# Output sums written over the pointwise result's plane and stored from there

### What is the reference?

```python
# x: (16, 512, 64, 64) float32
x = x + _L0_conv_ref(_gn(x), bases)     # attention over 64 bases, 3 rounds, then reconstruction
x = x + _L1_conv_ref(_gn(x), ...)       # the block below
# _L1_conv_ref:
h = depthwise3x3(x) + dw_b
h = relu(_bn(h, ...)); h = _prune(h, 4.0)
h = pointwise1x1(h) + pw_b
h = relu(_bn(h, ...)); h = _prune(h, 0.001)   # a channel whose maximum is below the threshold becomes 0
```

### What was edited?

The sum is written to `res` instead of `feat`, and stored from `res`. The rest of the diff is the waits that this needs. A result of plane u > 0 waits for the store of its own part of plane u-1 (before: for that part's sum). The next image's halves wait for the sums that last read their memory (before: for all stores of the plane). The first high halves of the next image's attention, which lie in the same memory as `res`, wait for the stores of plane 3.

```diff
-        y_out = [sem(f"y_out{u}", PARTS, 16) for u in range(T)]
+        y_out = [sem(f"y_out{h}", T, 16) for h in range(PARTS)]
...
                         sp.wait_ge(y_ok, nth(y_ok, b, PARTS * u + h + 1))
-                        sp.dma_start(ov[b, u, :, px], feat[:, u, px]).then_inc(y_out[u], 16)
+                        sp.dma_start(ov[b, u, :, px], res[:, px]).then_inc(y_out[h], 16)
...
             def lo_a(batch, t):
                 pool.wait_ge(a_hi, nth(a_hi, batch, 2 * t + 2))
+                if batch > 0 and t < T - 1:
+                    pool.wait_ge(y_ok, nth(y_ok, batch - 1, PARTS * t + 6))
...
                 if b_free is not None and t < T - 1:
-                    act.wait_ge(y_out[t], nth(y_out[t], b_free, PARTS))
+                    act.wait_ge(y_ok, nth(y_ok, b_free, PARTS * t + 2 * (h + 1)))
...
                 act.wait_ge(pw_ok, nth(pw_ok, b, n + 1))
-                if u > 0 and j % (NC // PARTS) == 0:
-                    act.wait_ge(y_ok, nth(y_ok, b, PARTS * (u - 1) + 1 + j // (NC // PARTS)))
+                if u > 0:
+                    act.wait_ge(y_out[j], nth(y_out[j], b, u))
...
                     act.wait_ge(att_ok, nth(att_ok, b, n + 1))
+                    if n == 0 and b > 0:
+                        for h in range(PARTS):
+                            act.wait_ge(y_out[h], nth(y_out[h], b, 0))
...
             def low_a(batch, t):
                 dve.wait_ge(a_hi, nth(a_hi, batch, 2 * t + 2))
+                if batch > 0 and t < T - 1:
+                    dve.wait_ge(y_ok, nth(y_ok, batch - 1, PARTS * (t + 1)))
...
-                    dve.scalar_tensor_tensor(feat[:, u, px], res[:, px], mask2, feat[:, u, px],
+                    dve.scalar_tensor_tensor(res[:, px], res[:, px], mask2, feat[:, u, px],
                                              ALU.mult, ALU.add).then_inc(y_ok, 1)
```

More of the change, by code:

```diff
@@ L488, in _ @@
                 body(b, b == B - 1)
-            for u in range(T):
-                sp.wait_ge(y_out[u], nth(y_out[u], B, 0))
+            for h in range(PARTS):
+                sp.wait_ge(y_out[h], nth(y_out[h], B, 0))
         @block.gpsimd
```

### Where does the old version spend its time?

One profiled execution on the slowest core, in us unless ns is written; L12 is line 12 of the kernel. 1 busy time (PEld: TensorE's weight loads), 2 busy tenths in 40 slices (PEclk: granted clock), 3 DMA queues, 4 the chain that ended last, 5 costly groups with the idle time before them and its releaser, 6 DMA issues.

```text
span 692.7 us, 16720 instructions; the slowest of 8 cores (687.6 to 692.7 us)
## 1 busy us (share of the span) xinstructions
PE 591.6 (85%) x7273; PEld 336.5 (49%) x7273; DVE 454.6 (66%) x692; ACT 364.9 (53%) x521; POOL 190.9 (28%) x134
## 2 busy tenths in 40 slices
PE   0344979989889999899967979899979999999993
PEld 0313864847444445344434774748444444444441
DVE  4789683626459999874668775445459999812333
ACT  0467452212319897757445943122325988775552
POOL 1442113232104674401220411332203665410000
PEclk9975999999989999999998999999989999999997
DMA  8800010002355632702616130000365542003333
GB/s 245 308 2 1 3 64 1 3 1 69 118 160 145 158 101 63 242 29 94 193 50 243 62 123 2 3 1 5 120 171 143 161 126 66 21 4 118 122 122 121
DMA packets 28410, 65.56 MB, mean 95 GB/s; under 512 B 5898, under 2 KB 14130, under 8 KB 26930
## 3 DMA queue, kind: packets, MB, share of 16 engines
q1 hardware_dynamic: 27760, 64.35, 30.5%
q10 hardware_dynamic: 578, 0.15, 0.1%
HBM read 35.82 MB, written 17.83 MB: 77 GB/s over the span
## 4 chain that ended last, share of the span: by engine, by line
PE 42%; DVE 41%; DMA 6%; issue 5%; ACT 5%; POOL 1%; SPq 0%; DVEq 0%; ACTq 0%
PE banks L1471 15%; DVE banks L1037 12%; PE banks L1298 9%; PE banks L1331 7%; DVE feat L969 5%; DVE feat L1065 4%; DVE pad L998 4%; PE banks L1338 3%; DVE bn_s L821 3%; PE banks L1314 2%; DVE small L844 2%; DMA pad<-x 2%; DMA y<-feat 2%; DMA att<-pad 1%; PE banks L1444 1%
## 5 line engine op out<-in xcount | busy, mean ns | idle before, releaser
L1471 PE MATMUL banks<-pix,w 128*128 128x512 f16 x768 | 172.5, 385 | 1.2 <-ACT work L659 0.7
L1444 PE MATMUL banks<-pad,diag 64*64 64x512 f16 x648 | 149.5, 385 | 7.5 <-DMA att<-pad 7.5
L1446 PE MATMUL banks<-att,diag 64*64 64x512 f16 x648 | 149.5, 385 | 0.0
L1448 PE MATMUL banks<-att,diag 64*64 64x512 f16 x648 | 149.5, 385 | 0.0
L1450 PE MATMUL banks<-pad,diag 64*64 64x512 f16 x648 | 149.5, 385 | 0.0
L1471 PEld LDWEIGHTS banks<-pix,w 128*128 128x128 f16 x768 | 75.5, 100 | 93.1 <-issue 6.3
L1444 PEld LDWEIGHTS banks<-pad,diag 64*64 64x64 f16 x648 | 68.0, 108 | 67.3 <-issue 17.0
L1037 DVE SCALAR_TENSOR_TENSOR banks<-feat,small,banks 128x1024 f32<-128x1024 f32 (+1 forms) x72 | 91.2, 1270 | 1.5
L558 POOL TENSOR_TENSOR pix<-work,pix 128x1024 f16<-128x1024 f32 x32 | 68.3, 2134 | 83.2 <-ACT pix L667 83.2
L677 ACT ACTIVATE att<-banks,c,i 128x512 f32<-128x512 f32 x64 | 49.2, 775 | 62.0 <-PE banks L1471 49.8
L1450 PEld LDWEIGHTS banks<-pad,diag 64*64 64x64 f16 x648 | 68.0, 108 | 5.9
(11 more groups left out here) (217 smaller groups left out, 1057.7 us busy)
## 6 DMA issues: line engine op xcount, KB each, us to landing
stage<-x SPq DMA_DIRECT2D x32, 512.0 KB, 5.2
y<-feat SPq DMA_DIRECT2D x64, 256.0 KB, 3.0
att<-pad SPq DMA_DIRECT2D x128, 82.5 KB, 2.5
pad<-x SPq DMA_DIRECT2D x3, 2048.0 KB, 12.4
stage<-x SPq DMA_DIRECT2D x2, 2048.0 KB, 10.6
stage<-x SPq DMA_DIRECT2D x2, 1024.0 KB, 8.6
att<-x SPq DMA_DIRECT2D x1, 2048.0 KB, 21.1
feat<-x SPq DMA_DIRECT2D x1, 2048.0 KB, 22.9
```

The lines of the kernel that those rows point to most:

```text
L1444: mm(out[1][0:H], diag[0:H, t % 2, ws, i, 0, :], img16[0:H, xs, r + HR:r + ROWS, dx:dx + WW], start=first, stop=end)
L1446: mm(out[1][H:P], diag[0:H, t % 2, ws, i, 1, :], swap[0:H, k_sw, xs, dy:dy + HR, dx:dx + WW], start=first, stop=end)
L1448: mm(out[0][0:H], diag[H:P, t % 2, ws, i, 1, :], swap[H:P, k_sw, xs, dy:dy + HR, dx:dx + WW], start=first, stop=end)
L1471: ins = mm(pw_ps[n], w16[:, t, ws, u * P:(u + 1) * P], hid[:, j, t, hs, :], start=(t == 0 and ws + hs == 0), stop=(t == T - 1 and ws == 1))
```

### How long did it take before?

| | |
|---|---|
| median of 3 runs | 693.54 us (693.2 to 695.05) |
| profiled execution, its own time | 694.44 us |
| its span (core 7, the slowest) | 692.7 us |
| PE busy | 591.6 us (85%) |
| DVE busy | 454.6 us (66%) |
| ACT busy | 364.9 us (53%) |
| POOL busy | 190.9 us (28%) |
| store of one part, issue to landing, median | 3.0 us |
| granted TensorE clock, 357 to 361 us (0.23 us busy) | 1.00 |
| granted TensorE clock, 361 to 366 us | 0.66 |

### Did it help?

Slower: a run takes 0.72% more time than it did.

With the change the kernel takes 698.74 us (median; before 693.54 us). The ratio is 1.0072, with a 95% interval of 1.0041 to 1.0103: slower by about 5 us. Some executions of both kernels, with a lower clock on one die, are left out of the ratio; the medians hold all of them. The profiled execution has a span of 696.9 us on its slowest core, core 3 (before: 692.7 us, core 7).

What follows compares the result with a forecast made beforehand. At the handover from image 0 to image 1 four engines run in one ring; late stores delay planes 2 and 3, +5 to +9 us at the end, taken as +7: 700.5 us, 8 times in 10 between 697 and 705.

Steps and rivals of the forecast that it cites:

- Result 0 of plane 2 moves from 333.21 to about 344.5 us: Handover from image 0 to 1: this result waits for plane 1's first store, which took 11.3 us behind a load.
- TensorE then stands idle some 7 us and resumes at a low clock: Plane 2, ahead of tile 4: idle some 7 us, then low clock; tile 6 and the statistics matmul 4 to 7 us later.
- The removed wait of 7.07 us brings nothing: ScalarE's wait for stores before the next image's high halves, at 349.57 us: not gained, since those halves follow result 4.
- About +2.7 us reach the load of the fourth plane: Handover: half of the 4 to 7 us delay is hidden by VectorE's other waits; about +2.7 us reach this load.
- Result 0 of plane 3 moves to 375.4 us: Handover: moves from 364.93 us, as plane 2's first store took 7.8 us behind the load.
- Tile 4 of plane 3 starts near 381 us, after a gap, and +7 us reach the end: Tile 4, before at 375.83 us, follows ScalarE's copy after result 2; no slack afterwards, +5 to +9 us, taken as +7.
- Harmless in plane 1 and in the last image: Added store wait costs nothing there: undisturbed store 3.0 us; TensorE needs result 0 only four tiles of 2.75 us later.
- The stores share one queue with the 2 MB loads: Handover: the load issued at 332.64 us stands ahead of plane 1's stores, the first issued at 333.1 us.
- The other side: Store parts land early enough beside the load, the 7.07 us wait goes, about 690 us; chance of faster 0.05.

### Why was the prediction right, and where it was off?

The kernel became slower by 0.7% (698.74 against 693.54 us, ratio 1.0072, interval 1.0041 to 1.0103). The main cause: by writing the sums into the one plane that all pointwise results share, the change makes the results of the next plane wait until the stores have landed, and in the handover between the two images the first stores of planes 1 and 2 land only behind a 2 MB load that was issued before them. With the sums of planes 1 and 2 alone put back into `feat`, the kernel took 692.13 us against 693.93 us of the kernel before (ratio 0.9979), and the handover, from the first store of plane 0 to the reload of the weights, took 89.93 us where it takes 94.82 us with the full change and 89.98 us before it.

- **Result 0 of plane 2 moves from 333.21 to about 344.5 us: right.** It started at 343.99 us. The store that it waits for was issued at 333.07 us and took 10.8 us.
- **TensorE then stands idle some 7 us and resumes at a low clock: right.** The gap was 6.50 us, the granted clock behind it 0.50 (1.2 GHz), and the statistics matmul of the third plane came 6.5 us later (355.45 against 348.92 us).
- **The removed wait of 7.07 us brings nothing: right.** The wait is gone, but the high halves start at 351.54 us, later than the 349.57 us with it, because they follow results that are themselves late. With the sums of planes 1 and 2 in `feat` the wait was there again (6.1 us) and the kernel was no slower than before.
- **About +2.7 us reach the load of the fourth plane: right in size.** It was 2.45 us in the median of the cores; the rest of the 6.6 us was hidden by VectorE's other waits.
- **Result 0 of plane 3 moves to 375.4 us: right.** It started at 374.74 us.
- **Tile 4 of plane 3 starts near 381 us, after a gap, and +7 us reach the end: this term was too large.** So the time itself was right (698.74 us, in the range of 697 to 705 us), but 1.8 us under the 700.5 us that were named. Tile 4 started at 379.77 us after a gap of 0.69 us and ran at the full clock, and the handover grew by 4.84 us, just under the +5 to +9 us that were given. The two delays overlap and don't add: with the sums of plane 2 put back into `feat` the handover grew by 4.2 us, with those of plane 1 put back by 3.7 us, with neither by 4.8 us. What was missed is that the first delay, too, ends in a tile at the low clock (tile 3 took 5.20 us, and 4.48 to 5.20 us over the eight cores), and ScalarE's lateness hides behind that tile: the gap ahead of tile 4 was at most 0.95 us on every core.
- **Harmless in plane 1 and in the last image: right.** The last image's pointwise tiles took 73.34 us before and after.
- **"The stores share one queue with the 2 MB loads": true, but not what makes them late.** With the loads issued from ScalarE's queue the first store of plane 1 still took 11.2 us on the slowest core, and the ratio was 1.0058. In these runs the store landed behind the load that was issued before it, in either queue, and between 338 and 345 us of the changed kernel the DMA engines were busy for 0.93 of the time. With the loads in that other queue and also cut into eight pieces, issued in turn with the stores, the first store had two pieces ahead and took 4.9 us (median of the cores). But the load then took 14.8 us and not 9.8, the statistics came late in place of the results, and the ratio was 1.0049. In the kernel before, load and stores together move 4 MB between 332.6 and about 349.5 us; in these runs an earlier store went with a later load.
- **The other side (stores land early enough beside the load, 690 us) did not come about.** Even where the first store landed after 4.9 us, the kernel won nothing, as the load was later.

How the 4.84 us divide between waiting and the low clock is left open: keeping TensorE busy through the gap wasn't tried.

### What carries over to other kernels?

Before a buffer is stored from the place that the next stage writes, look for what the DMA engines will be doing at that moment, not at the median landing time: here the median was 3.0 us, and in the kernel before the first store behind the load took 8.6 to 11.3 us on the eight cores. Count what has been issued ahead of the store in every queue, and what moving it does to the load. A wait seen in the trace is a gain only if what stands ahead of it on its engine doesn't become later; here 7 us of wait were removed, and the instruction behind it started 2 us later. Two delays in one chain of engines that wait for each other should be tested one at a time and together, as they may overlap: here +4.2 and +3.7 us gave +4.8 us. Look at all eight cores before a figure is read from one: with the load cut in another queue the first store took 6.6 us on the slowest core and at most 5.2 us on the other seven.

### What did the runs show of the hardware that I had not expected?

A store of 256 KB in a queue with no load landed 11.2 us after its issue, because a 2 MB load had been issued 0.5 us before it from another engine's queue. With the load issued there in eight pieces and the stores between them, the first store landed after 4.0 to 6.6 us, ahead of the third piece on every core, and behind the two that had been issued before it (on two cores up to 0.15 us before the second). With all eight pieces ahead of it in its own queue it landed behind the eighth. With the pieces and the stores in two queues, only 28 of the 1,024 pairs of a piece and a store in the handover landed in another order than they were issued in. Whether rows of 16 KB and of 2 KB differ in this is not shown.

The longer TensorE stood idle, the more often the next tile was slow. Ahead of tile 3 of plane 3 it stood 1.98 to 3.20 us on the sixteen cores of the kernel before and of the one with the sums of planes 1 and 2 in `feat`; the tile took 2.75 us on eight of them and 3.75 to 5.31 us on the other eight. On the sixteen cores of the changed kernel and of the one with the sums of plane 2 alone put back into `feat` it stood 4.56 to 4.71 us, and the tile took 4.48 to 5.24 us on all.
